# A two-layer decoder: output weights copied later, three scores ahead in the last group, query rows scaled on POOL

## The edit

The copies of the high part of the output weights, two halves, move in ACT's queue from units 2 and 3 ahead of the query eviction to unit 2 behind it and unit 3 ahead of it; in the last group to units 3 and 4. The scaling of the query rows moves from DVE to POOL, directly behind the power, and DVE's `query_rows` is called only before the loop. POOL's order in a group becomes first scaled tile, low parts 0 and 1, second scaled tile, low parts 2 and 3, third and fourth. The copy of half of the second group's query weights moves ahead of group 0. One projection add on DVE moves from unit 0's end to before the low rows. In the last group TensorE makes the scores of unit u + 3 in unit u.

```diff
+            def query_scaled(n, slot):
+                query_power(n, slot)
+                pool.wait_ge(q_power, n + 1)
+                y = yb[:, slot, :].rearrange("p (j d) -> p j d", d=HD)
+                pool.tensor_tensor(y, y, qpw[:, 4 * slot:4 * slot + 4].unsqueeze(2).broadcast_to([P, J, HD]), ALU.mult)\
+                    .then_inc(q_norm, 1)
...
                     values_low(g, 1)
+                if more:
+                    query_scaled(g * T + T, 0)
                 wo_low(g, (0, 1))
                 if more:
-                    query_power(g * T + T, 0)
+                    query_scaled(g * T + T + 1, 1)
                 wo_low(g, (2, 3))
                 if more:
-                    query_power(g * T + T + 1, 1)
-                    query_power(g * T + T + 2, 0)
-                    query_power(g * T + T + 3, 1)
+                    query_scaled(g * T + T + 2, 0)
+                    query_scaled(g * T + T + 3, 1)
...
             query_high(2, 2)
+            wq_high_half(1, 0)
...
-                    if first and u == 0:
-                        wq_high_parts(1)
-                    if more and u == 0 and not first:
+                    if more and u == 0:
                         wq_high_half(g + 1, 1)
...
-                    if u in (2, 3):
-                        wo_high_half(g, u - 2)
+                    if more and u == 3:
+                        wo_high_half(g, 1)
                     if more and u >= 4:
                         query_high(g * T + T + u - 4, u - 4)
                     if more and 2 <= u < 6:
                         query_square(g * T + T + u - 2, u % 2)
+                    if more and u == 2:
+                        wo_high_half(g, 0)
+                    if not more and u in (3, 4):
+                        wo_high_half(g, u - 3)
...
+                    if u == 0 and not first:
+                        add_projection(g * T - 3, 1)
                     if u < 7:
                         rows_low(g, u + 1)
...
-                    if u < 3 and not first:
+                    if 0 < u < 3 and not first:
                         add_projection(g * T - 3 + u, 1 + u)
...
-                    if more and 3 <= u < 7:
-                        query_rows(g * T + T + u - 3, (u - 3) % 2)
...
-                    if u < 6:
+                    if more and u < 6 or u == 0:
                         unit_scores(g, u + 2)
                     elif more:
                         unit_scores(g + 1, u - 6)
+                    if not more and u < 5:
+                        unit_scores(g, u + 3)
```

More of the change, by code:

```diff
@@ L941, in ao_high @@
                                bank[AO_BANK[t]][:].rearrange("p (c q) -> p c q", c=C), ACT.Copy).then_inc(xt_high, 1)
-            def wq_high_parts(g):
-                for h in range(2):
-                    wq_high_half(g, h)
             def wo_high_half(g, h):
```

## The computation

```python
q = (hidden_states @ q_proj_w.T).reshape(B, Q, NUM_HEADS, HEAD_DIM).transpose(0, 2, 1, 3)   # 32 heads of 128
k = ...; v = ...                                                                           # 8 heads of 128
q = rmsnorm(q, q_norm_w)          # w * (q * rsqrt(mean(q * q) + eps))
k = rmsnorm(jnp.repeat(k, n_rep, axis=1), k_norm_w)
scores = jnp.einsum('bhqd,bhkd->bhqk', q, k) * scale + attention_mask
attn = jax.nn.softmax(scores, axis=-1)
out = jnp.einsum('bhqk,bhkd->bhqd', attn, v)
return out.transpose(0, 2, 1, 3).reshape(B, Q, NUM_HEADS * HEAD_DIM) @ o_proj_w.T
```

## Where the time went without the edit

| | |
|---|---|
| time, median of 3 runs | 777.5 us (771.23 to 778.65) |
| time of the profiled execution | 777.14 us |
| span of the profiled execution | 775.4 us |
| PE busy in the span | 663.5 us (86%) |
| DVE busy | 575.6 us (74%) |
| ACT busy | 501.0 us (65%) |
| POOL busy | 342.0 us (44%) |
| one middle group, 553.30 to 603.90 us | 50.60 us: PE 46.62, DVE 40.43, ACT 37.73, POOL 21.28 |
| from 704.80 to 748.00 us (most of the last group) | 43.20 us: PE 30.54, DVE 29.85, ACT 20.83, POOL 13.64 |

### Profiler output for the unedited kernel

The page is one execution under the profiler, slowest core; times in us unless marked ns, Lnnn a source line. Parts: engine busy times, 40 slices in busy tenths (PEclk is TensorE's granted clock), DMA queues, the critical chain, the costliest instruction groups (busy, mean ns, idle before and its releaser), DMA issues.

```text
span 775.4 us, 13537 instructions
## 1 busy us (share of the span) xinstructions
PE 663.5 (86%) x3680; PEld 503.6 (65%) x3680; DVE 575.6 (74%) x1416; ACT 501.0 (65%) x995; POOL 342.0 (44%) x338
## 2 busy tenths in 40 slices
PE   5788997888898758968989989889998898897695
PEld 2364875666676546646767767767777677675484
DVE  3767667777777656787859679779597796886666
ACT  1852238778888753577858668778687686876410
POOL 0145996555555434444334443533443524422333
PEclk9969998999999978989999999999999999999998
DMA  8720303544444660055764547456645665475601
GB/s 310 276 110 1 135 1 62 93 81 88 89 95 94 120 123 28 8 133 129 141 136 83 136 113 156 85 124 144 135 89 128 135 140 132 80 158 127 127 11 54
DMA packets 208210, 85.47 MB, mean 110 GB/s; under 512 B 188144, under 2 KB 192752, under 8 KB 208176
## 3 DMA queue, kind: packets, MB, share of 16 engines
q1 hardware_dynamic: 208176, 85.07, 47.7%
HBM read 37.86 MB, written 1.05 MB: 50 GB/s over the span
## 4 chain that ended last, share of the span: by engine, by line
PE 44%; DMA 16%; DVE 16%; issue 7%; ACT 7%; POOL 5%; SPq 4%; DVEq 0%; ACTq 0%; POOLq 0%
PE bank L1748 13%; PE bank L1750 12%; PE bank L1749 12%; DMA ptb<-phl 8%; DMA woraw<-in_woT 6%; SPq L447 3%; PE bank L1771 3%; DVE p L1575 3%; DVE px L1562 2%; PE bank L2068 2%; DMA pta<-p 2%; DVE phl L1391 1%; POOL wkl L527 1%; DVE otl L1584 1%; DMA w0raw<-in_w0T 1%
## 5 line engine op out<-in xcount | busy, mean ns | idle before, releaser
L1001 ACT ACTIVATE p<-px,small 128x512 f16<-128x512 f32 x128 | 91.4, 715 | 56.0 <-DVE small L1570 55.8
L1562 DVE CUSTOM_DVE_ANT_0 px<-bank,mk 128x512 f32<-128x512 f32 x128 | 85.8, 688 | 47.9 <-PE bank L1750 45.5
L993 ACT ACTIVATE px<-px,small 128x512 f32<-128x512 f32 x128 | 91.3, 715 | 25.0 <-DVE small L1562 24.8
L1575 DVE SCALAR_TENSOR_TENSOR p<-px,small,p 128x512 f16<-128x512 f32 x128 | 95.0, 783 | 0.8 <-ACT p L1001 0.8
L636 POOL TENSOR_TENSOR wol<-woraw,woh 128x512 fp32r<-128x512 f32 x32 | 42.1, 1335 | 66.0 <-ACT woh L951 66.0
L655 POOL TENSOR_TENSOR small<-small,half 128x4 f32<-128x4 f32 x32 | 32.2, 1008 | 73.3 <-DVE small L1539 71.8
L1748 PE MATMUL bank<-wql,xth 128*128 128x512 f32 x128 | 53.7, 419 | 11.8 <-ACT yb L971 11.8
L1430 DVE CUSTOM_DVE_ANT_0 rowp<-bank,bias 128x128 f32<-128x128 f32 (+1 forms) x128 | 40.5, 354 | 24.5 <-PE bank L1934 22.4
L863 ACT ACTIVATE rowp<-rowp,nrm 128x128 f32<-128x128 f32 (+1 forms) x128 | 52.1, 450 | 9.9 <-DVE nrm L1430 9.5
L1748 PE MATMUL bank<-wol,oth 128*128 128x512 f32 x128 | 52.5, 411 | 5.3 <-DVE xr L1591 4.2
L1748 PE MATMUL bank<-kl,qth 128*128 128x512 f32 x128 | 56.4, 441 | 0.4 <-DVE qtl L1551 0.4
(11 more groups left out here) (261 smaller groups left out, 2058.8 us busy)
## 6 DMA issues: line engine op xcount, KB each, us to landing
wqraw<-in_wqT SPq DMA_DIRECT2D x8, 1024.0 KB, 5.5
woraw<-in_woT SPq DMA_DIRECT2D x8, 1024.0 KB, 5.6
waraw<-in_waT SPq DMA_DIRECT2D x1, 3072.0 KB, 15.8
ctxn<-in_ctx SPq DMA_DIRECT2D x2, 1024.0 KB, 13.9
ctr<-in_ctxT SPq DMA_DIRECT2D x8, 256.0 KB, 3.0
wkraw<-in_wkT SPq DMA_DIRECT2D x1, 2048.0 KB, 7.7
wvraw<-in_wvT SPq DMA_DIRECT2D x1, 2048.0 KB, 8.0
m<-in_m0T SPq DMA_DIRECT2D x2, 512.0 KB, 3.9
```

The lines of the kernel that those rows point to most:

```text
L993: act.activation(px[k][:], px[k][:], ACT.Exp, scale=-1.0, bias=xmx[:, k:k + 1], accum_out=xz[:, k:k + 1]).then_inc(s_exp, 1)
L1001: act.activation(p16[u % 2][:, q, 0, :], px[k][:], ACT.Copy, scale=xzi[:, k:k + 1]).then_inc(r_high, 1)
L1562: dve.tensor_tensor_reduce(px[k][:], bank[k][:], mk[:, q, :], -1.0, 3e38, ALU.add, ALU.min, xmx[:, k:k + 1]).then_inc(s_max, 1)
L1575: dve.scalar_tensor_tensor(p16[u % 2][:, q, 1, :], px[k][:], xzi[:, k:k + 1], p16[u % 2][:, q, 0, :], ALU.mult, ALU.subtract).then_inc(r_l ...
```

## On the chip

The kernel now needs 2.7% less time.

The kernel after the change takes 754.48 us (median of 4 runs, 752.99 to 756.63) against 776.33 us before (4 runs, 771.23 to 778.65): a ratio of 0.9729, 95% interval 0.9673 to 0.9786, or 21.9 us less.

What follows compares the result with a forecast made beforehand. The prediction took TensorE to bound the middle groups, busy 46.6 of some 50.6 us. Its gains, 12 us in six groups and 2.5 in the last, gave 777.5 - 14.5 = 763 us, range 756 to 770.

Steps and rivals of the forecast that it cites:

- should give back 2.5 us: Last group: the output weights' copy one unit later, with scores ahead so VectorE does not wait, gives back 2.5 us.
- the rest being bound by transposes: Last group: of ScalarE's 3.23 us and TensorE's 3.29 us stall, what exceeds the 2.5 us stays bound by transposes.
- 2.0 us for each of six groups: 12 us: Middle groups: TensorE's waits before the query product (1.27 us) and output product (0.72 us) go, 12 us in all.
- I count nothing: Query scaling moved from VectorE to POOL in each group: no gain or loss, POOL being idle over half the group.
- the forecast's other side: Every group: POOL's longer chain delays query transposes and holds VectorE's small scalings, 3 us a group, 786 us; slower, chance 0.05.
- Group 0 is taken as even: Group 0 of cross attention: no gain or loss counted from the change.

## Afterwards

### Why the prediction was too small

The kernel became 21.9 us faster where 14.5 were forecast, to 754.5 us. Between the two profiled executions 13.8 us lie in the six middle groups (12 forecast; six times the 2.09 us that a steady group gained is 12.5), 7.5 in the end (2.5 forecast), and 2.9 ahead of them (nothing forecast). The main cause of the gain is the order of work in the group that repeats, and it is worth more together than in parts. A middle group takes 50.61 us before. With ScalarE's queue order as the only edit (the output weights copied later) it takes 50.37; with the query scaling on POOL, and POOL's order for it, as the only edit 51.97; with both (and the scores ahead, which act in the last group only) 49.49, 2.24 us less than the two differences would add up to. A projection add that VectorE makes one step earlier, and which frees the bank that TensorE projects into, takes it to 48.52. In totals, the later copies alone took the kernel to 771.65 us against 776.3, the scaling on POOL alone to 785.44 and the scores three ahead in the last group alone to 772.99: the three differences, -4.7, +9.1 and -3.3 us, sum to about +1, and the whole change is at -21.9.

Point by point:

- *The last group "should give back 2.5 us", "the rest being bound by transposes".* This is the step that failed, the term that was mis-sized most: 7.5 us from unit 6 of the seventh group to the end (89.25 to 81.78). The scores ahead were counted for nothing of their own; as the only edit they gave 3.8, at the same granted clock (0.93), and VectorE's 8.1 us of waits for scores went. The later copies as the only edit gave 2.2, about what was counted, but that profile had a granted clock of 0.98 over the end where before had 0.93, so how much of the 2.2 is the clock is not shown. Where the rest of the 7.5 comes from is open: with the scaling put back on VectorE the end still gained 6.1 us, and the last group scales no queries. That transposed rows bind TensorE afterwards was right: with the scores ahead it waited 2.18 and 2.70 us for them.
- *"2.0 us for each of six groups: 12 us", by taking the weights' wait off TensorE's path.* The sum nearly came out, by luck; the step did not. The later copies alone give a middle group 0.24 us, although TensorE's idle time ahead of the query product fell from 11.8 to 0.7 us over the kernel. The forecast took the stall that the profile shows for the time that would be won. With it gone, something else ended last: the query power stood on POOL behind two low parts of the weights, VectorE's scaling took 1.78 us beside the following low parts in place of 0.68, and TensorE waited for the scaled rows, 1.31 us in one group and 7.7 us over six, where it had waited 8.6 us for the eviction. The power's place is only part of it: moved ahead of the low parts, it took a group from 49.55 to 49.10 us. On a kernel that already scales on POOL, the same later copies are worth 2.48 us a group (51.97 to 49.49).
- *The scaling on POOL: "I count nothing".* That it need not count by VectorE's busy time was right: VectorE is busy for 577.2 us with 28 operations fewer, 575.6 before. It counts by what stands around it. With copies later and the add earlier, the whole move takes a group from 49.55 to 48.52 us, about half of it by the earlier power. On the old queues the same move costs 1.36 us a group. That is the loss which the forecast's other side named (POOL's longer chain makes the query transposes late and holds VectorE), by half of its mechanism: VectorE was held beside POOL's low parts of the weights (a small scaling 1.24 us, and two low rows of the softmax 2.72 us in place of 1.40, which that sentence left out), but no row has TensorE waiting for the rows that POOL scaled. The 786 us of that side do not follow from its 3 us a group, which over the seven groups that scale make 763 + 21 = 784.
- *The projection add* was not in the sum at all: 0.97 us a group on top of the rest, where TensorE waited 3.8 us over six groups without it, and 0.82 on the later copies, of the 2.09 us that a middle group gained. On the kernel before it was not tried alone.
- *"Group 0 is taken as even":* 0.9 us less, with a granted clock of 1.00 where before had 0.95, so the change's share in it is not shown. And 2.0 us of the difference of the two profiled spans lie ahead of cross attention, in code that did not change, where the eight profiles differ by up to 6.1 us.

The Trainium skill warns, in "Perfetto Trace Analysis", section "Optimizing Scalar/DVE Operations", that moving work between VectorE and GpSimd might not help, as they share a read port of the SBUF. The runs agree with "might": the same move costs 9.1 us in one queue order and is worth 7.0 in another. What stays open: why the move of the multiplication itself to POOL is worth its half although VectorE's low rows get longer by it (899 to 977 ns on average) was read from no single wait.

### What to carry to other kernels

A stall on the bounding engine is not the gain of its removal: here 11.1 us less idle time ahead of the query product brought 0.24 us a group, some 1.4 us in six, and taking away a wait of 0.63 us a group for a bank brought 0.97. Before a stall is counted, follow the operation that becomes early through each queue, and look at what stands ahead of its next step there. Parts of a change of order can be worth little, or cost, one at a time: time pairs of them as well, by the stage that repeats (here two kernels with the same middle groups differed by 0.05 us) and not by the total, and check the granted clock of each stage that is compared. Read small moves of a bank's release as seriously as the named ones. In a stretch bound by latency, price a deeper lookahead by all the waits that it removes, not just the longest, less those that grow: 8.1 us of waits gone gave 3.8 us here.

### What the runs showed of the hardware

VectorE's low rows of the softmax, with two inputs of 128x512 in SBUF, took 0.74 us each alone and up to 1.77 us beside POOL's subtractions; the mean of the weights' low parts among these rose from 1335 to 1561 ns. VectorE's score operation, which reads a PSUM bank and the mask, stayed at 688 to 690 ns in every kernel. This agrees with the Trainium skill, "SBUF — State Buffer", section "Who interferes with whom": a VectorE instruction with two SBUF inputs contends with a GpSimd instruction that reads the SBUF; one with at most one, outside the two-port modes, does not. An operation need not be large to be held: the softmax's small scaling of 128x2 values took 0.16 us elsewhere and 1.24 us beside two low parts. POOL's multiplication of 128x512 by four values of a partition took 1.04 us, less than the 1.3 us of a subtraction of two full tiles by which the forecast priced it. In the last group of the kernel before TensorE stood still for 3.29 us and then ran at a granted clock of 0.50, the 1.2 GHz level, from 713 to 715 us; with the weights copied later the stall was gone and the clock stayed at 1.00 through that part of the group.
